# Every 21st gathered column of two max-pooling layers is picked by TensorE with 0/1 matrices

**Profile.** One profiled execution on the slowest core, in us unless ns is written; L12 is line 12 of the kernel. 1 busy time (PEld: TensorE's weight loads), 2 busy tenths in 40 slices (PEclk: granted clock), 3 DMA queues, 4 the chain that ended last, 5 costly groups with the idle time before them and its releaser, 6 DMA issues. The chain is left out here.

```text
span 3553.7 us, 36263 instructions
## 1 busy us (share of the span) xinstructions
PE 1892.7 (53%) x10027; PEld 1425.9 (40%) x10027; DVE 1663.2 (47%) x3659; ACT 786.0 (22%) x2278; POOL 2004.5 (56%) x2054
## 2 busy tenths in 40 slices
PE   3470002920000590000346999937999997359995
PEld 3230001510000340000246999934555554359995
DVE  4334444343333653333482000058999996542223
ACT  2113440100000210000022333323555553111110
POOL 2777776677776677777621222207777773313331
PEclk9555555555555655555657999978999998579997
DMA  4666665576666367666413123137888874235424
GB/s 115 202 204 204 202 206 185 174 228 203 204 203 206 106 199 249 206 206 206 162 53 116 36 85 130 56 115 219 243 239 244 243 244 151 82 110 173 133 86 133
DMA packets 261328, 600.50 MB, mean 169 GB/s; under 512 B 54656, under 2 KB 147165, under 8 KB 261071
## 3 DMA queue, kind: packets, MB, share of 16 engines
q0 software_dynamic: 94688, 260.18, 25.6%
q1 hardware_dynamic: 141500, 313.51, 24.5%
q10 hardware_dynamic: 25011, 25.36, 2.9%
HBM read 341.66 MB, written 258.21 MB: 169 GB/s over the span
## 5 line engine op out<-in xcount | busy, mean ns | idle before, releaser
L1297 POOL DMA_INDIRECT sb_layer_state<-dram_table,sb_src_at x1176 | 1148.8, 977 | 439.1 <-issue 438.2
L1335 DVE SCALAR_TENSOR_TENSOR sb_layer_state<-sb_layer_state,sb_keep_neg 128x256 f32<-128x256 f32 x1173 | 570.1, 486 | 916.5 <-DMA sb_layer_state<-dram_table,sb_src_at 840.6
L1683 POOL DMA_INDIRECT sb_att_at_src<-dram_head_table,sb_tile_src x416 | 441.5, 1061 | 211.0 <-issue 211.0
L2503 PEld LDWEIGHTS ps_L_ffn_h<-sb_new,sb_L_ffn_w_in 128*128 128x128 f32 x3840 | 450.4, 193 | 9.7 <-issue 1.9
L2503 PE MATMUL ps_L_ffn_h<-sb_new,sb_L_ffn_w_in 128*128 128x128 f32 x3840 | 451.6, 276 | 2.4 <-ACT sb_new L2547 2.4
L1434 PE MATMUL ps_layer_y<-sb_ident,sb_layer_state 128*128 128x128 f32 x6 | 2.1, 448 | 839.9 <-DVE sb_layer_state L1335 839.9
L2653 POOL DMA_INDIRECT dram_L_ffn_rows_out<-sb_new,sb_L_ffn_place x120 | 118.2, 985 | 493.3 <-DVE sb_new L2600 282.2
L1434 PEld LDWEIGHTS ps_layer_y<-sb_ident,sb_layer_state 128*128 128x128 f32 x6 | 0.9, 203 | 840.9 <-DVE sb_layer_state L1335 840.9
L2515 PE MATMUL ps_L_ffn_o<-sb_L_ffn_w_out,sb_new 128*128 128x256 f32 x1408 | 323.4, 379 | 0.0
L2515 PEld LDWEIGHTS ps_L_ffn_o<-sb_L_ffn_w_out,sb_new 128*128 128x128 f32 x1408 | 258.3, 190 | 30.3
L1287 ACT COPY sb_layer_x_t<-ps_layer_x 128x256 f32<-128x256 f32 x75 | 27.9, 373 | 980.8 <-PE ps_layer_x L1447 980.8
(11 more groups left out here) (390 smaller groups left out, 2998.3 us busy)
## 6 DMA issues: line engine op xcount, KB each, us to landing
dram_states<-sb_layer_state SPq DMA_DIRECT2D x165, 896.0 KB, 4.4
dram_head_states<-sb_cur SPq DMA_DIRECT2D x52, 1088.0 KB, 5.4
sb_L_ffn_w_in<-in_L_ffn_w_dram SPq DMA_DIRECT2D x38, 512.0 KB
sb_layer_state<-dram_table,sb_src_at POOLq DMA_INDIRECT x1176, 3.1
sb_att_nodes<-dram_tile_nodes SPq DMA_DIRECT2D x52, 256.0 KB, 6.5
sb_L_ffn_w_in<-in_L_ffn_W_dram SPq DMA_DIRECT2D x11, 1024.0 KB
sb_L_ffn_w_out<-in_L_ffn_W_dram SPq DMA_DIRECT2D x11, 1024.0 KB
sb_L_ffn_w_out<-in_L_ffn_w_dram SPq DMA_DIRECT2D x19, 512.0 KB
```

The source lines that it names most:

```text
L1297: pool.indirect_dma_start(out=state[:, c % U, :], out_offset=None, in_=table, in_offset=bass.IndirectOffsetOnAxis(ap=g.src_at[:, c:c + 1], ...
L1335: dve.scalar_tensor_tensor(out=state[:, c % U, :], in0=state[:, (c - 1) % U, :], scalar=g.keep_neg[:, c:c + 1], in1=state[:, c % U, :], op ...
L1683: pool.indirect_dma_start(out=at_src[:, t % SLOTS, :], out_offset=None, in_=table, in_offset=bass.IndirectOffsetOnAxis(ap=g.tile_src[:, t: ...
L2503: last = pe.matmul(ps_h[:, s, (j * HC + c) * P:(j * HC + c + 1) * P], w_in[:, k, j, half, c * P:(c + 1) * P], row_t[:, s, half * P:(half + ...
```

**Old kernel.**

- time before, median of 3: 3558.25 us (3555.26 to 3558.35)
- the profiled execution's own time: 3555.57 us
- its span: 3553.7 us
- busy: PE / PEld / DVE / ACT / POOL: 1892.7 / 1425.9 / 1663.2 / 786.0 / 2004.5 us
- mean granted TensorE clock over the span: 0.717 of full speed
- DRAM traffic: 600.50 MB, mean 169 GB/s

**Reference program.**

```python
def _pool_max(h, edge_src, edge_dst):
    pooled = jax.ops.segment_max(h[edge_src], edge_dst, num_segments=N)
    cnt = jax.ops.segment_sum(jnp.ones((edge_dst.shape[0],), h.dtype), edge_dst, num_segments=N)
    return jnp.where((cnt > 0)[:, None], pooled, jnp.zeros((), h.dtype))
...
p2 = _pool_max(x, edge_src, edge_dst)
y2 = jax.nn.relu(jnp.concatenate([x, p2], axis=1) @ Wm2.T + bm2)
x = _layernorm(y2 + x, ln2_g, ln2_b)
p3 = _pool_max(x, edge_src, edge_dst)
y3 = jax.nn.relu(jnp.concatenate([x, p3], axis=1) @ Wm3.T + bm3)
x = _layernorm(y3 + x, ln3_g, ln3_b)
```

**Modification.** In layers 2 and 3 (`share=3`) the last column of every third group (columns 20, 41, ..., 377; 18 in each layer) is no longer gathered. VectorE spreads the column's 128 sources along the free axis (`widen`, then a product with the identity on TensorE), compares them with the node numbers of all 25 blocks into a 0/1 matrix of 128 x 25 x 128 (`build_hot`), and TensorE multiplies that matrix with the resident `x`, 25 accumulating products (`pick_rows`), so that the wanted rows stand in PSUM, where the running maximum reads them. One 0/1 matrix and two PSUM rows are there in turn. The blocks of the product with the weights are done three after each pick, not all at the start; the preparations for the attention move to later groups; in layer 3 the ring has six groups, not seven.

```diff
--- before.py
+++ after.py
@@ -611,7 +611,7 @@
         self.local_b, self.flags = sb("local_b", [P, 4, P], BF16), sb("flags", [P, 4, 2, P])
         self.attr_part = sb("attr_part", [P, 9, 4, P], BF16)
         self.comes, self.one, self.goes = sb("comes", [P, 4]), sb("one", [P, 4]), sb("goes", [P, 4])
-        self.goes_wide, self.row, self.end = sb("goes_wide", [P, 4, P]), sb("row", [P, 4]), sb("end", [P, 2, 4])
+        self.goes_wide, self.row, self.end = self.within, sb("row", [P, 4]), sb("end", [P, 2, 4])
         self.ps = g.ps("tiles", [P, 512], ctx=ctx)
         self.chain, self.local_ready, self.flags_ready = g.sem("tables_chain"), g.sem("local_ready"), g.sem("flags_ready")
         self.attr_ready, self.goes_ready = g.sem("attr_ready"), g.sem("goes_ready")
@@ -1202,7 +1202,7 @@


 @staged
-def pool_layer(g, name, table, states, x, weights, bias, product, residual, out, next_table=None, moments=False, first=False, windows=False, tables=False):
+def pool_layer(g, name, table, states, x, weights, bias, product, residual, out, next_table=None, moments=False, first=False, windows=False, tables=False, share=0):

@@ -1211,7 +1211,7 @@

     nc = g.nc
     COLS = 7
-    RING = 7
+    RING = 6 if share and tables else 7
     U = COLS * RING
     R, BANKS = 5, 3
     SLOTS = 2 * R
@@ -1228,15 +1228,17 @@
     got = g.dma_counts[0:RING + 3]
     last_got = g.dma_counts[0:SLOTS]
     stored = [g.sem(f"{name}_stored{k}") for k in range(RING)]
-    ends_got, ends_stored = g.dma_counts[RING + 3], g.dma_counts[RING + 4]
+    ends_got, ends_stored = g.dma_counts[10], g.dma_counts[11]
     states_v = states.rearrange("(p c) f -> p c f", p=P)

     def landed(j):
         q = got[RING + j - last + 2] if j > last - 3 else got[j % RING]
-        return q, 16 * sizes[j] if j > last - 3 else 16 * COLS * (j // RING + 1)
-
-    for j, n in enumerate(sizes):
-        landed(j)[0].made = landed(j)[0].made + 16 * n
+        return q, 16 * (gathered[j] if j > last - 3 else sum(gathered[j % RING:j + 1:RING]))
+
+    by_pe = [starts[j] + COLS - 1 for j in range(share - 1, last - 2, share)] if share else []
+    gathered = [n - (at + COLS - 1 in by_pe) for at, n in zip(starts, sizes)]
+    for j in range(len(sizes)):
+        landed(j)[0].made = landed(j)[0].made + 16 * gathered[j]

     with ExitStack() as ctx:
         state = g.sb(name + "_state", [P, U, D], ctx=ctx)
@@ -1244,9 +1246,17 @@
         end_row = g.sb(name + "_end_row", [P, D], ctx=ctx)
         x_t = g.sb(name + "_x_t", [P, BANKS, D], ctx=ctx)
         last_row, best = state[:, 0:SLOTS, :], state[:, SLOTS:SLOTS + R, :]
+        if share:
+            wide_ready, spread, hot_ready, row_ready = (g.sem(name + "_wide_ready"), g.sem(name + "_spread"),
+                                                        g.sem(name + "_hot_ready"), g.sem(name + "_row_ready"))
+            share_chain = g.sem(name + "_share_chain")
+            ids, src_f = g.sb(name + "_ids", [P, NB], ctx=ctx), g.sb(name + "_src_f", [P, len(by_pe)], ctx=ctx)
+            src_wide = g.sb(name + "_src_wide", [P, P], ctx=ctx)
+            hot = g.sb(name + "_hot", [P, NB, P], ctx=ctx)
         ps_x = g.ps(name + "_x", [P, BANKS, 512], ctx=ctx)
         ps_y = g.ps(name + "_y", [P, BANKS, 512], ctx=ctx)
         ps_t, ps_c = ps_y[:, BANKS - 1, :], g.ps(name + "_c", [P, 512], ctx=ctx)
+        shared_row = lambda i: (ps_x if i % 2 else ps_y)[:, BANKS - 1, 0:D]
         if first:
             ps_count = g.ps("node_counts", [P, 512], F32, ctx)
             counting = NodeCount(g, ctx)
@@ -1294,6 +1304,8 @@
                         if c >= U and c % COLS == 0:
                             before = c // COLS - RING
                             pool.wait_ge(stored[before % RING], 16 * (before // RING + 1))
+                        if c in by_pe:
+                            continue
                         pool.indirect_dma_start(
                             out=state[:, c % U, :], out_offset=None, in_=table,
                             in_offset=bass.IndirectOffsetOnAxis(ap=g.src_at[:, c:c + 1], axis=0))\
@@ -1321,9 +1333,29 @@

             @block.vector
             def _(dve):
+                def widen(i):
+                    if i >= 1:
+                        dve.wait_ge(spread, i)
+                    dve.tensor_scalar(src_wide[:], g.ones[:], src_f[:, i:i + 1], None, ALU.mult).then_inc(wide_ready, 1)
+
+                def build_hot(i):
+                    dve.wait_ge(spread, i + 1)
+                    if i >= 1:
+                        dve.wait_ge(row_ready, i)
+                    dve.scalar_tensor_tensor(out=hot[:], in0=ps_c[:, 0:P].unsqueeze(1).broadcast_to([P, NB, P]),
+                                             scalar=0.0, in1=ids[:].unsqueeze(2).broadcast_to([P, NB, P]),
+                                             op0=ALU.add, op1=ALU.is_equal).then_inc(hot_ready, 1)
+
                 dve.memset(runs[:, :, 0:1], -BIG)
                 if first:
                     counting.split(dve)
+                if share:
+                    ch = Chain(dve, share_chain)
+                    ch.mark(dve.tensor_scalar(ids[:], g.ramp[:, 0:NB], g.first_node[:, 0:1], None, ALU.add))
+                    ch.link(dve.tensor_copy(src_f[:], g.src_at[:, by_pe[0]:by_pe[-1] + 1:COLS * share]))
+                    widen(0)
+                    build_hot(0)
+                    widen(1)
                 for j, (at, n) in enumerate(zip(starts, sizes)):
                     q, upto = landed(j)
                     dve.wait_ge(q.sem, q.at(upto))
@@ -1332,8 +1364,12 @@
                             dve.sem_inc(reached, 1)
                             continue
                         dve.wait_ge(reached, c)
+                        row = state[:, c % U, :]
+                        if c in by_pe:
+                            dve.wait_ge(row_ready, by_pe.index(c) + 1)
+                            row = shared_row(by_pe.index(c))
                         dve.scalar_tensor_tensor(out=state[:, c % U, :], in0=state[:, (c - 1) % U, :],
-                                                 scalar=g.keep_neg[:, c:c + 1], in1=state[:, c % U, :],
+                                                 scalar=g.keep_neg[:, c:c + 1], in1=row,
                                                  op0=ALU.add, op1=ALU.max).then_inc(reached, 1)
                     if first:
                         at = HALVES_A_GROUP * (j - COUNT_FROM)
@@ -1345,15 +1381,19 @@
                             counting.range(dve, ps_count)
                         if at == counting.HALVES + 3 * HALVES_A_GROUP:
                             counting.offsets(dve, ps_count)
+                    if share and j % share == 0 and j // share + 1 < len(by_pe):
+                        build_hot(j // share + 1)
+                        if j // share + 2 < len(by_pe):
+                            widen(j // share + 2)
                     if windows and j == 3:
                         g.tiles.split_encode(dve)
-                    if windows and j == 10:
+                    if windows and j == 12 * share:
                         g.tiles.windows_dve(dve)
                     if tables and j == 2:
                         g.tiles.tables_dve(dve)
                     if tables and j in (4, 5, 6):
                         g.tiles.attr_dve(dve, j - 4)
-                    if tables and j == 9:
+                    if tables and j == 9 * share + 1:
                         g.tiles.take_dve(dve)

                 dve.wait_ge(turned, 1)
@@ -1413,8 +1453,7 @@
                     g.weights.turn_later(pe)
                     pe.wait_ge(g.weights.copied, len(g.weights.blocks) + 1)
                     pe.wait_ge(g.weights.small, g.weights.n_small)
-                turn(0)
-                for b in range(NB):
+                def mix(b):
                     if b + 1 < NB:
                         turn(b + 1)
                     pe.wait_ge(x_copied, b + 1)
@@ -1425,9 +1464,39 @@
                         pe.matmul(ps_y[:, b % 2, 0:D], x_t[:, b % 2, j * P:(j + 1) * P], weights[:, j, :],
                                   start=(j == 0), stop=False)
                     pe.matmul(ps_y[:, b % 2, 0:D], g.ones[0:1, :], bias, start=False, stop=True).then_inc(x_multiplied, 1)
+
+                def spread_sources(i):
+                    pe.wait_ge(wide_ready, i + 1)
+                    if i >= 1:
+                        pe.wait_ge(hot_ready, i)
+                    pe.matmul(ps_c[:, 0:P], src_wide[:], g.ident[:], start=True, stop=True).then_inc(spread, 1)
+
+                def pick_rows(i):
+                    pe.wait_ge(hot_ready, i + 1)
+                    if i >= 2:
+                        pe.wait_ge(reached, by_pe[i - 2] + 1)
+                    for b in range(NB):
+                        end = pe.matmul(shared_row(i), hot[:, b, :], x[:, b, :], start=(b == 0), stop=(b == NB - 1))
+                    end.then_inc(row_ready, 1)
+
+                turn(0)
+                if share:
```

(20 more changed lines are left out.)

**Forecast.** While a layer pools, GpSimd's gather issue was taken to set the pace; 36 gathers fewer at 1.25 us each take 45 us off the path, with the replacement hidden, giving 3,514 us, range 3,505 to 3,535 us.

**Effect.** Change in run time: -1.1%.

| | before | after |
|---|---|---|
| median | 3556.76 us (3553.98 to 3558.35, 4 runs) | 3517.28 us (3516.83 to 3519.11, 4 runs) |
| ratio | | 0.9891, 95% interval 0.9874 to 0.9908 |
| span of the profiled execution | 3553.7 us | 3515.6 us |
| busy PE / DVE / POOL | 1892.7 / 1663.2 / 2004.5 us | 2266.6 / 1793.6 / 1938.0 us |
| mean granted TensorE clock | 0.717 | 0.80 |

The kernel became 39.5 us faster. TensorE works 374 us more and VectorE 130 us more; only GpSimd works less, 66 us. Some 35 us of that are the 36 gathers; most of the rest are gathers of the attention layer (411.3 us after, 441.5 before), which also took 409.7 us with all 36 gathers issued again, so that part isn't theirs.

The account below looks back on a forecast made before the run.

Parts of the forecast that it names:

- 36 intervals of 1.25 us: Pooling in layers 2 and 3: 18 gathers fewer in each, 36 x 1.25 us = 45 us off the path.
- The price of a gather: GpSimd in layers 2 and 3: 980 ns busy plus 0.33 us idle; a gather removed is worth about 1.25 us.
- The replacement fits beside it: Matrix and pick in layers 2 and 3 must fit into three groups of gathers, about 26 us.
- the 0/1 matrix at 3.5 us: VectorE in layers 2 and 3: 3,200 elements a partition, estimated from 512 elements at 746 ns and 256 at 486 ns.
- a pick at some 15 us: TensorE in layers 2 and 3: 25 products of 128x256, 26 us at the low clock or 13 us at the high.
- Three blocks of the product: TensorE behind each of the first nine picks: 12 us at the low clock, 27 us with the pick.
- The strongest way to the other side: Low TensorE clock through the picks: some 610 us a layer instead of 500, about 3,780 us; slower given 0.08.
- the tail and all later stages: Behind the last column: the tail stays, and nothing but the 36 gathers goes away on the path.

**Why the prediction was right.**

**The main cause.** While a layer pools, GpSimd's issue of indirect DMAs sets the pace, and every gather taken away gives back one issue interval. That was the forecast: 36 intervals of 1.25 us, 45 us in all, and a time of 3,514 us (3,505 to 3,535). The change took away 18 in each of two layers; the gathers of layer 2 went from 500.65 to 477.53 us and those of layer 3 from 504.67 to 481.76 us, 46.0 us together, and the kernel went from 3556.8 to 3517.3 us. With all gathers issued again and everything else of the change left in, the gain was gone (ratio to before 1.000, interval 0.999 to 1.001). With the gathers left out and nothing in their place the ratio was 0.988, and with the change 0.989, with intervals that overlap. With layer 3 alone changed it was 0.994.

A gather taken away takes its transfer with it, too. That the issue sets the pace and not the load of the transfers is seen in the kernel before: behind the last column of layer 2, where no group is stored, GpSimd gathers rows of the same size. The queues moved 106 GB/s there, against 203 GB/s among the groups, and the gathers still came 1.25 us apart (a gather there, then busy by engine, clock, DMA share and GB/s among the groups and there):

```profile
1162.84 0.95 POOL L1316 DMA_INDIRECT sb_layer_state<-dram_states,sb_last_at  x1 [0.30 <-issue]
...
1000.00:1100.00 100.00, 0.00 (x0) 0.00 (x0) 37.41 (x78) 0.00 (x0) 76.23 (x79) 0.50 0.61 203
1157.80:1176.60 18.80, 15.01 (x64) 10.86 (x64) 11.39 (x39) 4.47 (x12) 14.21 (x15) 0.77 0.36 106
```

**The price of a gather: 1.25 us forecast, 1.28 us measured.** I read it from the gap between two gathers in the timeline (0.95 us and 0.30 us of issue gap), not from the mean busy time alone. In the spans of the gathers it is 46.0 / 36 = 1.28 us, because about every seventh gather took 1.1 to 1.2 us, not 0.95 us.

**The replacement fits beside it: right.** I put the 0/1 matrix at 3.5 us from two smaller operations of VectorE; it took 3.49 us. I put a pick at some 15 us; it took 11 to 14 us. Three blocks of the product, which I had put at 12 us at the low clock, took about 7 us behind a pick (657.8 to 664.6 us), because the clock was up. TensorE so had more room than I thought: in layer 2 VectorE waited 4.1 us for it, at the layer's start, and no running maximum waited for a picked row.

**The strongest way to the other side, the clock that stays low.** I had put the time at about 3,780 us if TensorE's clock stayed low through the picks. It didn't happen: the granted clock was 0.83 and 0.74 in the two halves of layer 2's gathers, 0.50 there before. The danger was real, though. With every pick done twice a pick took 23.4 us, near the 26 us that one would cost at the low clock, and the kernel took 3600 us, 1.1% slower than before. There the matrix and the pick stood in series, 27.6 us for a period in which GpSimd needs 25.5 us, and GpSimd had to wait for buffers that were not yet stored. TensorE's slack is thus less than a factor of two. That there would be none at the low clock is an estimate, since no run held the clock low: 26 us for a pick and 3.5 us for the matrix are 29.5 us, more than the 25.5 us. The Trainium skill, "TensorE: Matmul & The Clock Gate", Part 1, says that "the default state is throttled, and activity releases the throttle"; the picks agree with it (0.50 before, 0.83 after). The product of before, which kept TensorE busy for 38.80 of 40 us and stayed at 0.50, does not.

**What would have upset the sum another way.** The building of the 0/1 matrix, a long operation on VectorE, could have held up GpSimd's issue: 36 matrices of 3.5 us are 126 us. In the timeline after, a matrix runs from 782.98 to 786.46 us, and the gathers beside it keep their pace (from 640 to 1560 us the mean gather took 979 ns, 980 ns before):

```profile
781.68 1.15 POOL L1309 DMA_INDIRECT sb_layer_state<-dram_table,sb_src_at  x1 [0.30 <-issue]
783.14 0.94 POOL L1309 DMA_INDIRECT sb_layer_state<-dram_table,sb_src_at  x1 [0.30 <-issue]
784.39 0.95 POOL L1309 DMA_INDIRECT sb_layer_state<-dram_table,sb_src_at  x1 [0.30 <-issue]
785.64 0.95 POOL L1309 DMA_INDIRECT sb_layer_state<-dram_table,sb_src_at  x1 [0.30 <-issue]
```

The Trainium skill, "SBUF — State Buffer", section "SBUF: two separate sides", describes such a hold-up, for VectorE's two-port modes; this operation, float32 with one operand from PSUM, shows none.

**Where 45 us became 39.5 us.** I took the tail and all later stages for unchanged, and that step was wrong, though too small to upset the forecast. In the profiled executions the gathers gave 46.0 us and the span fell by 38.1 us. Of the difference of 7.9 us, 4.8 us are one gap: between layer 2's last operation and the first of the normalisation VectorE stood idle for 5.07 us, 0.30 us before. My reason for it, TensorE's longer program, is refuted: the gap was there (4.35 us) without any picks and absent (0.30 us) with all picks and all gathers. The number of GpSimd's operations is refuted too: with a small memset for each missing gather it was 4.97 us. What it hangs on beyond the missing gathers is open. The other 3 us are a balance: 5.2 us were lost behind layer 3's last gather, 2.0 us gained ahead of layer 3. Of the loss, 2.7 us lie in the attention, which from its first gather to the first store of its carried rows took 631.7 us after and 629.0 us before. With all gathers issued again, and the time of before, it took 631.8 us, so this is no price of the missing gathers. Nor are 3 us more than single executions differ by: 13 of the kernel before lay between 3555.95 and 3562.97 us.

**What to carry to other kernels.**

Where one engine issues small DMAs without a pause, as here, the price of each is the distance from one start to the next in the timeline, and work given to idle engines is worth that much per DMA as long as it keeps the period. Check the replacement against the period in series with what it shares a buffer with (here pick plus matrix, some 17 us of 25.5 us), not by the busy share of its engine, and at the clock that the engine will be granted. Doubling the replacement is a cheap experiment that shows how much room is left.

**What was not expected of the hardware.**

Before, TensorE was busy for 38.80 of 40 us in the product at the start of layer 2 and the granted clock stayed at 0.50 (1.2 GHz); two products of 128x256 took 2.08 us. The same blocks right behind a pick of 25 products ran at 1.03 to 1.13 us for two, so the spread product became cheaper without any change of its own. It gained no time here, since TensorE wasn't on the path: with all gathers issued again the kernel had the time of before.

At the boundary between two stages a gap of 4 to 5 us came and went with 18 gathers that lay long before it, and no engine's busy time accounts for it.
